# Identity products and batch-norm moments at the end of a two-layer sequence kernel

## Chip, cores and metric

The kernel runs on one core of a Trainium2 chip. The metric is the device time of one execution in microseconds; the profile's times are counted from the start of its span, and engines are named as the profile names them: PE (matrix products), PEld (its weight loads), DVE (vector), ACT (scalar activations), POOL (general), SP (which issues most DMAs).

## What is computed

Sixteen sequences of 256 tokens and 256 features go through an attention-like layer and a feed-forward layer; each ends in a residual sum and a layer norm. What the change touches is the second norm:

```python
def _layernorm(x, axis=-1, eps=1e-05):
    m = jnp.mean(x, axis=axis, keepdims=True)
    v = jnp.var(x, axis=axis, keepdims=True)
    return (x - m) / jnp.sqrt(v + eps)
...
h = silu(x @ w_gate) * (x @ w_up)          # 256 -> 1024
h_sparse = keep the two largest |h| of every four
return h_sparse @ w_down                   # 1024 -> 256
...
x = _layernorm(x + _L0_ffn_ref(x, ...), axis=-1)
```

## The kernel before

The 4096 tokens are cut into 8 chunks of 512 (`CHUNKS`), a chunk into 4 token tiles of 128 (`NT`). Every engine has one queue of instructions written out by hand, in order, and semaphores tie the queues together. The feed-forward layer of a chunk has two groups of four 128-wide blocks; for each block PE makes gate and up products (`gate_up`), ACT takes the silu (`silu`) and the magnitude (`magnitude`), DVE multiplies (`times_up`), and once a group is whole DVE finds the kept members (`pair_up` to `select`). ACT and DVE split the result into a high and a low part (`hs_high`, `hs_low`, `end_high`, `end_low`), and PE multiplies it with the down weights, three products for each tile and block (`down`, L1163 to L1165). The down products of a chunk gather in two PSUM banks, two tiles in each: `ps_y`, and for the last chunk `ps_a`.

The norm of a chunk then goes over four engines. DVE adds the normed input x1 to the PSUM tile, writes the sum over x1 and gathers the row sums (`residual2`, L745). POOL turns these into the negative mean (`mean`, L319). ACT squares the deviations with a running sum (`squares2`, L493). POOL makes the reciprocal deviation with a power of -0.5 and the shift (`deviation`, L324 to L328), and ACT and POOL each norm half of the tiles (`norm2`, L499 and L377). SP stores the chunk.

Chunks overlap: the second group's down products and the norm of chunk p = c - 1 lie in the turn of chunk c. The last turn (`last_turn` of ACT and DVE, `last_turn_end` of PE) has chunk 6 as p and chunk 7 as c. There the second group of chunk 7 is selected in two token halves (`end_group(c, part)`, L862 to L877), each followed by its `end_high` and `end_low`, so that PE can begin with the first two tiles. On ACT `end_high` stands behind a wait for all of chunk 6's down products, since both use the same buffer. DVE's `residual2(6)` comes only after both halves of chunk 7, and `residual2(7)` waits for POOL's mean of chunk 6. POOL, with nothing to do in the last turn until then, norms chunk 6 and chunk 7 one after the other. SP stores chunk 6 whole and chunk 7 in two halves.

Of the kernel before, what the change touches and what calls it, by code (L numbers as in the profile page):

```python
# [15 lines left out]
P = 128  # L16
# [17 lines left out]
def seq_postln_kernel(nc, x, x_t, w_qk, w_vg, w_o, w_gu, w_down, columns, out):  # L34
# [5 lines left out]
    with ExitStack() as ctx:  # L40
# [84 lines left out]
                        for w in (hs_h, hs_l))  # L125
        moments = sb("moments", [P, NT, 6], F32)
        meanvar = sb("meanvar", [P, NT, 2], F32)
        early = sb("early", [NK, 8], F32)

        ps_g = [psum(f"ps_g{k}") for k in range(2)]  # L130
# [11 lines left out]
        whi, wlo, wlo_pool = sem("whi"), sem("wlo"), sem("wlo_pool")  # L142
        dup_hi, dup_lo = sem("dup_hi"), sem("dup_lo")
        part_done, part_hi, part_lo = sem("part_done"), sem("part_hi"), sem("part_lo")
        moment_step, early_done = sem("moment_step"), sem("early_done")
        wd_hi, wd_lo = sem("wd_hi"), sem("wd_lo")

# [32 lines left out]
        @block.sync  # L180
        def _(sp):
            def load_x(n):
                sp.dma_start(xin[n % 2][:], x_v[n]).then_inc(x_loaded[n % 2], 16)

            def load_xT(n):
                for k in range(KT):
                    sp.dma_start(xT_in[n % 2][:, k].rearrange("p (b t) -> p b t", b=CB),
                                 xt_v[n][:, k]).then_inc(xT_loaded[n % 2][k], 16)

            def copy(dst, src, done):  # L190
                sp.dma_start(dst.bitcast(F32), src.bitcast(F32)).then_inc(done, 16)

            def stack_q(n):
                copy(qdup[0:D], qk0[0:D], stacked_q0)
                copy(qdup[D:P], qk0[0:D], stacked_q0)

            def stack(n):
                sp.wait_ge(qk_lo, n * 2 - 1)
                stack_q(n)
                copy(kst[0][0:D], qk0[D:P, 1], stacked_q0)  # L200
                copy(kst[0][D:P], qk0[D:P, 0], stacked_q0)
                sp.wait_ge(qk_lo, n * 2)
                stack_k12(n)

            def stack_k12(n):
                copy(kst[1][0:D], k12[0:D, 0], stacked_12)
                copy(kst[1][D:P], k12[0:D, 1], stacked_12)
                copy(kst[2][0:D], k12[D:P, 1], stacked_12)
                copy(kst[2][D:P], k12[D:P, 0], stacked_12)

            def store_y(c):
                sp.wait_ge(y_ready, c * NT + NT)
                sp.dma_start(out_v[c], x1[c % 2][:]).then_inc(y_stored[c % 2], 16)

            sp.dma_start(cols[:], columns).then_inc(small_in, 16)
            load_xT(0)
            sp.wait_ge(const_set, 1)
            sp.dma_start(powers_dram[:, 0:P], zeros[:]).then_inc(powers_out, 16)
            sp.wait_ge(dpow_ready, 1)
            sp.dma_start(powers_dram[:, P:P + POW].rearrange("k (p j) -> p k j", p=P), dpow[:]).then_inc(powers_out, 16)  # L220
            sp.wait_ge(powers_out, 32)
            for part, width in ((slice(0, P), P), (slice(P, SC), T)):
                sp.dma_start(wmask[:, :, part],
                             bass.AP(tensor=powers_dram.tensor, offset=powers_dram.offset,
                                     ap=[[1, P], [POW + P, NK], [1, width]])).then_inc(mask_in, 16)
            load_xT(1)
            sp.dma_start(wo_raw, w_o).then_inc(wo_in, 16)
            load_gate_up(sp, 0)
            load_x(0)
            load_gate_up(sp, 1)  # L230
            sp.wait_ge(s_done, HEADS)
            stack(1)
            load_x(1)
            sp.dma_start(wd_raw[0], w_down[0]).then_inc(wd_in[0], 16)
            sp.wait_ge(xT_lo, 2 * KT)
            sp.dma_start(wd_raw[1], w_down[1]).then_inc(wd_in[1], 16)
            load_xT(2)

            def turn(c):
                n = c + 1  # L240
                load_xT(n + 2)
                store_y(c - 1)
                stack(n + 1)
                sp.wait_ge(x1_ready, n * NT + NT)
                load_x(n + 2)

            sp.wait_ge(wd_lo, NG)
            load_xT(3)
            sp.wait_ge(x1_ready, NT)
            load_x(2)  # L250
            stack(2)
            sp.wait_ge(x1_ready, 2 * NT)
            load_x(3)
            for c in range(1, CHUNKS - 3):
                turn(c)
            store_y(CHUNKS - 4)
            stack(CHUNKS - 1)
            for c in range(CHUNKS - 3, CHUNKS - 1):
                store_y(c)
            c = CHUNKS - 1  # L260
            for part in range(2):
                tiles = slice(2 * part, 2 * part + 2)
                if part == 0:
                    sp.wait_ge(y_ready, c * NT + NT // 2)
                else:
                    sp.wait_ge(y_end_ready, NT // 2)
                sp.dma_start(out_v[c][:, tiles], x1[c % 2][:, tiles]).then_inc(y_stored[c % 2], 16)
            sp.wait_ge(y_stored[0], 16 * (CHUNKS // 2))
            sp.wait_ge(y_stored[1], 16 * (CHUNKS // 2 + 1))
# [3 lines left out]
        def _(pool):  # L273
# [134 lines left out]
                hs_low(CHUNKS - 2, 1, k)  # L408
            stats2(CHUNKS - 2)

            halves = (slice(0, NT // 2), slice(NT // 2, NT))
            pool.wait_ge(shift2_ready, CHUNKS - 1)
            for half in halves:
                mean2(CHUNKS - 1, half)
            norm2(CHUNKS - 2, POOL_TILES)
            pool.wait_ge(y_ready, (CHUNKS - 1) * NT)
            for part, half in enumerate(halves):
                deviation2(CHUNKS - 1, half, part)
                norm2(CHUNKS - 1, (half.stop - 1,), part)


        @block.scalar
        def _(act):
# [61 lines left out]
            def end_high(c, part, k):  # L485
                m, cols = slice(2 * k, 2 * k + 2), slice(part * T, (part + 1) * T)
                act.wait_ge(hs_ready, c * 4 + (2 + 2 * part + k + 1))
                high(hs_h[1][:, m, cols], h[1][:, m, cols], hs_hi)

            def squares(c, r, nmean, nmean_ready, ssq, ssq_done, tiles=range(NT), part=0):  # L490
                act.wait_ge(nmean_ready, c + (1 + part))
# [100 lines left out]
            def last_turn(c):  # L592
                p = c - 1
                silu(c, 0, 0)
                magnitude(c, 0, 0)
                silu(c, 0, 1)
                hs_high(p, 1, 0)
                magnitude(c, 0, 1)
                silu(c, 0, 2)
                hs_high(p, 1, 1)  # L600
                magnitude(c, 0, 2)
                silu(c, 0, 3)
                magnitude(c, 0, 3)
                silu(c, 1, 0)
                silu(c, 1, 1)
                magnitude(c, 1, 0)
                silu(c, 1, 2)
                magnitude(c, 1, 1)
                silu(c, 1, 3)
                magnitude(c, 1, 2)  # L610
                hs_high(c, 0, 0)
                magnitude(c, 1, 3)
                hs_high(c, 0, 1)
                act.wait_ge(y_done, c * PAIRS)
                for part in range(2):
                    for k in range(2):
                        end_high(c, part, k)
                squares2(p)
                norm2(p, ACT_TILES, 0)
                for part in range(2):  # L620
                    squares2(c, (2 * part, 2 * part + 1), part)
                for part in range(2):
                    norm2(c, (2 * part,), part)

            xT_high(0, (0,))
            act.wait_ge(wqk_in, 16)
# [35 lines left out]
        def _(dve):  # L662
# [217 lines left out]
            def end_low(c, part, k):  # L880
                m, cols = slice(2 * k, 2 * k + 2), slice(part * T, (part + 1) * T)
                dve.wait_ge(hs_hi, c * 4 + (2 + 2 * part + k + 1))
                low(hs_l[1][:, m, cols], h[1][:, m, cols], hs_h[1][:, m, cols], hs_lo)

            def last_turn(c):
                p = c - 1
                times_up(c, 0, 0)
# [21 lines left out]
                for part in range(2):  # L909
                    end_group(c, part)  # L910
                    for k in range(2):
                        end_low(c, part, k)
                residual2(p)
                dve.wait_ge(nmean2_ready, c)
                residual2(c, ps_a)

            def low_gate_up(g, w, k):
                dve.wait_ge(whi, 4 + (g * 2 + w) * KT + k)
# [107 lines left out]
        def _(pe):  # L1026
# [122 lines left out]
            def down(c, g, m, drained=True, banks=ps_y, tiles=range(NT)):  # L1149
# [7 lines left out]
                for t in tiles:  # L1157
                    cols = slice(t * P, (t + 1) * P)
                    dst = banks[t // 2][:, (t % 2) * V:(t % 2 + 1) * V]

                    opens = g == 0 and m == 0 and t % 2 == 0
                    closes = g == NG - 1 and m == GRP - 1
                    pe.matmul(dst, hs_h[g][:, m, cols], wd_h[:, g, j], start=opens, stop=False, skip_group_check=True)  # L1163
                    pe.matmul(dst, hs_h[g][:, m, cols], wd_l[:, g, j], start=False, stop=False, skip_group_check=True)  # L1164
# [41 lines left out]
            def first_turn():  # L1206
# [16 lines left out]
                    x1T(1, k)  # L1223
                down(0, 0, 3, False)

            def last_turn_end(c):

                for m in range(GRP):
                    gate_up(c, 1, m)
                for m in range(GRP):  # L1230
                    down(c - 1, 1, m)
                for m in range(GRP):
                    down(c, 0, m, False, ps_a)
                for part in range(2):
                    for m in range(GRP):
                        if m % 2 == 0:
                            pe.wait_ge(hs_lo, c * 4 + (2 + 2 * part + m // 2 + 1))
                        down(c, 1, m, False, ps_a, range(2 * part, 2 * part + 2))
# [87 lines left out]
```

## Time and profile before

| what | value |
|---|---|
| median of 3 runs | 433.59 us (432.05 to 435.57) |
| the profiled execution, its own time | 432.21 us |
| its span | 430.4 us |
| PE busy | 402.8 us (94%) |
| DVE busy | 323.7 us (75%) |
| ACT busy | 196.8 us (46%) |
| POOL busy | 142.9 us (33%) |

The span is the profiler's window from the first to the last instruction; the execution's own time is 1.8 us longer. Busy time of pipelined instructions overlaps, so the distance from one start to the next says what an instruction costs in a row of equal ones; the duration says when its result is there.

### The profile page before, as it was taken

The numbers are of one execution on the slowest core, as the hardware profiler recorded it, in microseconds if no ns is written. First come the engines' busy times: TensorE is split into PE (matmuls) and PEld (weight loads), VectorE is DVE, ScalarE is ACT, GpSimd is POOL, SyncE is SP. The second block draws the span as 40 slices with busy tenths as digits, with TensorE's granted clock in tenths as the row PEclk, the third lists the DMA queues.
The fourth block names the chain that finished last, engine by engine and source line by source line (L and its number), as shares of the span: only waits on it lengthen the run. The fifth ranks groups of instructions, "written<-read, shape, count | busy, mean of one in ns | idle before, by whom it ended". The sixth has DMA issues, their size and how long they took to land.

```text
span 430.4 us, 6618 instructions
## 1 busy us (share of the span) xinstructions
PE 402.8 (94%) x2499; PEld 357.0 (83%) x2503; DVE 323.7 (75%) x565; ACT 196.8 (46%) x401; POOL 142.9 (33%) x203
## 2 busy tenths in 40 slices
PE   6997997999999999999999999999999999899960
PEld 3887885889988898989989898989889898788960
DVE  2576359995888779796888679796888679579980
ACT  4531444742383507742383507642383506554334
POOL 2308300504271316405271316405271316431005
PEclk9997899899999999999999999999999999999995
DMA  2957000190016100360015200340015000100002
GB/s 97 319 134 222 0 0 2 51 256 11 2 50 152 68 2 0 88 184 1 2 49 126 96 2 0 93 129 2 2 49 123 0 2 0 50 0 2 1 2 97
DMA packets 19974, 26.53 MB, mean 62 GB/s; under 512 B 2147, under 2 KB 15462, under 8 KB 19942
## 3 DMA queue, kind: packets, MB, share of 16 engines
q1 hardware_dynamic: 19654, 25.64, 20.6%
q8 instruction: 20, 0.33, 0.3%
q10 hardware_dynamic: 288, 0.46, 0.3%
q14 instruction: 12, 0.10, 0.1%
HBM read 12.72 MB, written 4.20 MB: 39 GB/s over the span
## 4 chain that ended last, share of the span: by engine, by line
PE 77%; DVE 12%; POOL 4%; ACT 3%; issue 2%; DMA 1%; POOLq 0%; SPq 0%; DVEq 0%; ACTq 0%
PE ps_g L1030 6%; PE ps_g L1032 6%; PE ps_g L1031 6%; PE ps_u L1030 6%; PE ps_y L1163 6%; PE ps_u L1032 6%; PE ps_u L1031 6%; PE ps_y L1164 5%; PE ps_y L1165 5%; PE ps_a L1080 4%; PE ps_a L1032 3%; PE ps_a L1031 3%; PE ps_a L1030 3%; PE ps_a L1098 2%; PE ps_a L1097 2%
## 5 line engine op out<-in xcount | busy, mean ns | idle before, releaser
L473 ACT ACTIVATE sil_all<-ps_g 128x512 f32<-128x512 f32 x64 | 37.9, 592 | 101.6 <-PE ps_g L1032 101.3
L1163 PE MATMUL ps_y<-wd_h,hs_h 128*128 128x256 f32 x224 | 65.7, 294 | 3.7 <-DVE hs_l L664 3.7
L765 DVE TENSOR_TENSOR h_all<-sil_all,ps_u 128x512 f32<-128x512 f32 x64 | 43.8, 684 | 28.5 <-PE ps_u L1032 24.5
L1164 PE MATMUL ps_y<-wd_l,hs_h 128*128 128x256 f32 x224 | 63.6, 284 | 0.0
L1165 PE MATMUL ps_y<-wd_h,hs_l 128*128 128x256 f32 x224 | 63.5, 283 | 0.0
L479 ACT ACTIVATE habs<-h_all 128x512 f32<-128x512 f32 x64 | 40.0, 626 | 31.4 <-DVE h_all L765 29.1
L1030 PE MATMUL ps_g<-x1T_h,wgu_h 128*128 128x512 f32 x128 | 52.1, 407 | 0.0
L1030 PE MATMUL ps_u<-x1T_h,wgu_h 128*128 128x512 f32 x128 | 50.8, 397 | 0.0
L1032 PE MATMUL ps_g<-x1T_h,wgu_l 128*128 128x512 f32 x128 | 50.6, 395 | 0.0
L1032 PE MATMUL ps_u<-x1T_h,wgu_l 128*128 128x512 f32 x128 | 50.5, 394 | 0.0
L1031 PE MATMUL ps_u<-x1T_l,wgu_h 128*128 128x512 f32 x128 | 50.5, 394 | 0.0
L1031 PE MATMUL ps_g<-x1T_l,wgu_h 128*128 128x512 f32 x128 | 50.4, 394 | 0.0
L425 ACT ACTIVATE hs_h<-h_all 128x1024 fp32r<-128x1024 f32 (+1 forms) x34 | 34.1, 1008 | 34.8 <-DVE h_all L798 23.0
L1163 PEld LDWEIGHTS ps_y<-wd_h,hs_h 128*128 128x128 f32 x224 | 43.0, 192 | 4.6 <-issue 4.1
L1164 PEld LDWEIGHTS ps_y<-wd_l,hs_h 128*128 128x128 f32 x224 | 43.0, 192 | 0.6
L1165 PEld LDWEIGHTS ps_y<-wd_h,hs_l 128*128 128x128 f32 x224 | 42.9, 191 | 0.0
L664 DVE TENSOR_TENSOR hs_l<-h_all,hs_h 128x1024 fp32r<-128x1024 f32 (+1 forms) x32 | 36.2, 1154 | 3.7 <-ACT hs_h L425 3.6
L294 POOL TENSOR_TENSOR zexp<-v_sb,zmax 128x12 f32<-128x12 f32 x8 | 1.6, 206 | 109.7 <-DVE zmax L692 109.7
L699 DVE TENSOR_TENSOR sw<-ps_a,wmask 128x384 f32<-128x384 f32 x36 | 20.0, 554 | 14.7 <-PE ps_a L1080 14.7
L1032 PEld LDWEIGHTS ps_u<-x1T_h,wgu_l 128*128 128x128 f32 x128 | 24.1, 188 | 5.6
L1032 PEld LDWEIGHTS ps_g<-x1T_h,wgu_l 128*128 128x128 f32 x128 | 24.1, 188 | 5.7
L1031 PEld LDWEIGHTS ps_u<-x1T_l,wgu_h 128*128 128x128 f32 x128 | 24.1, 188 | 5.2
(204 smaller groups left out, 997.6 us busy)
## 6 DMA issues: line engine op xcount, KB each, us to landing
xT_in<-in_x_t SPq DMA_DIRECT2D x16, 256.0 KB, 4.3
xin<-in_x SPq DMA_DIRECT2D x8, 512.0 KB, 4.0
qdup<-qk SPq DMA_DIRECT2D x14, 256.0 KB, 3.9
kst<-k SPq DMA_DIRECT2D x28, 128.0 KB, 2.8
out_y<-x SPq DMA_DIRECT2D x7, 512.0 KB, 2.9
h_all<-in_w_gu SPq DMA_DIRECT2D x4, 512.0 KB, 8.4
kst<-qk SPq DMA_DIRECT2D x14, 128.0 KB, 3.8
x<-in_w_down SPq DMA_DIRECT2D x1, 512.0 KB, 4.7
```

The costliest lines, as they stand in the source:

```text
L425: act.activation(dst, src, ACT.Copy).then_inc(signal, 1)
L473: act.activation(sil[m % 2], ps_g[m % 2][:], ACT.Silu).then_inc(sil_ready, 1)
L479: act.activation(habs[:, m], h[g][:, m], ACT.Abs).then_inc(abs_ready, 1)
L664: dve.tensor_tensor(dst, src, high_part.bitcast(F32), ALU.subtract).then_inc(signal, 1)
L699: dve.tensor_tensor(sw[u % 2][:], bank[:, 0:SC], wmask[:, u % NK, ::-1], ALU.mult).then_inc(masked, 1)
L765: dve.tensor_tensor(h[g][:, m], sil[m % 2], ps_u[m % 2][:], ALU.mult).then_inc(h_ready, 1)
L1030: pe.matmul(dst, wh, xh, start=first, stop=False)
L1031: pe.matmul(dst, wh, xl, start=False, stop=False)
L1032: return pe.matmul(dst, wl, xh, start=False, stop=last)
L1163: pe.matmul(dst, hs_h[g][:, m, cols], wd_h[:, g, j], start=opens, stop=False, skip_group_check=True)
L1164: pe.matmul(dst, hs_h[g][:, m, cols], wd_l[:, g, j], start=False, stop=False, skip_group_check=True)
L1165: mm = pe.matmul(dst, hs_l[g][:, m, cols], wd_h[:, g, j], start=False, stop=closes, skip_group_check=True)
```

## The change

PE adds x1 into the PSUM banks of chunks 6 and 7 by multiplying with the identity matrix `ident`: four products of 128x256 with both operands in F32 ahead of `down(6, 1)`, and four ahead of `down(7, 0)`, which open the banks in place of the first down product. For chunk 6, ACT copies the finished PSUM tiles to x1 with a running sum (`gather`), in place of DVE's `residual2`; the other steps of its norm stay, but ACT and POOL meet them earlier in their queues, between and behind the two halves of chunk 7's `end_high`. For chunk 7, DVE takes the moments of each tile from PSUM (`bn_stats`, `bn_aggr`), POOL adds the constant and takes the power for two tiles at a time, and DVE norms from PSUM (`end_norm`), half by half. SP waits for the halves of chunk 7 by `y_end_ready` alone.

```diff
@@ POOL
-            halves = (slice(0, NT // 2), slice(NT // 2, NT))
-            pool.wait_ge(shift2_ready, CHUNKS - 1)
-            for half in halves:
-                mean2(CHUNKS - 1, half)
             norm2(CHUNKS - 2, POOL_TILES)
-            pool.wait_ge(y_ready, (CHUNKS - 1) * NT)
-            for part, half in enumerate(halves):
-                deviation2(CHUNKS - 1, half, part)
-                norm2(CHUNKS - 1, (half.stop - 1,), part)
+            for part in range(2):
+                tiles = slice(2 * part, 2 * part + 2)
+                pool.wait_ge(end_mean, 2 * part + 2)
+                pool.nop(nofuse=True)
+                pool.tensor_scalar(end_rstd[:, tiles], meanvar[:, tiles, 1], EPS, None, ALU.add).then_inc(end_step, 1)
+                pool.wait_ge(end_step, 2 * part + 1)
+                pool.tensor_tensor(end_rstd[:, tiles], end_rstd[:, tiles], mhalf[:, tiles], ALU.pow).then_inc(end_step, 1)
@@ ACT
+            def gather(c, tiles):
+                for t in tiles:
+                    act.activation(x1[c % 2][:, t], ps_y[t // 2][:, (t % 2) * V:(t % 2 + 1) * V], ACT.Copy,
+                                   accum_out=sum2[:, t:t + 1]).then_inc(res2, 1)
@@ ACT last_turn
                 act.wait_ge(y_done, c * PAIRS)
-                for part in range(2):
-                    for k in range(2):
-                        end_high(c, part, k)
+                gather(p, (0, 1))
+                for k in range(2):
+                    end_high(c, 0, k)
+                gather(p, (2, 3))
                 squares2(p)
+                for k in range(2):
+                    end_high(c, 1, k)
                 norm2(p, ACT_TILES, 0)
-                for part in range(2):
-                    squares2(c, (2 * part, 2 * part + 1), part)
-                for part in range(2):
-                    norm2(c, (2 * part,), part)
@@ DVE
+            def end_moment(c, part):
+                dve.wait_ge(y_done, c * PAIRS + part + 1)
+                for t in (2 * part, 2 * part + 1):
+                    dve.bn_stats(moments[:, t], ps_a[part][:, (t % 2) * V:(t % 2 + 1) * V]).then_inc(end_moments, 1)
+                for t in (2 * part, 2 * part + 1):
+                    dve.wait_ge(end_moments, t + 1)
+                    dve.bn_aggr(meanvar[:, t], moments[:, t]).then_inc(end_mean, 1)
+
+            def end_norm(part):
+                dve.wait_ge(end_mean, 2 * part + 2)
+                dve.wait_ge(end_step, 2 * part + 2)
+                for t in (2 * part, 2 * part + 1):
+                    dve.tensor_scalar(x1[1][:, t], ps_a[part][:, (t % 2) * V:(t % 2 + 1) * V], meanvar[:, t, 0:1],
+                                      end_rstd[:, t:t + 1], ALU.subtract,
+                                      ALU.mult).then_inc(y_end_ready, 1)
@@ DVE last_turn
-                residual2(p)
-                dve.wait_ge(nmean2_ready, c)
-                residual2(c, ps_a)
+                end_moment(c, 0)
+                end_norm(0)
+                end_moment(c, 1)
+                end_norm(1)
@@ PE
-                    opens = g == 0 and m == 0 and t % 2 == 0
+                    opens = g == 0 and m == 0 and t % 2 == 0 and banks is ps_y
...
+            def add_x1(c, banks, opens):
+                for t in range(NT):
+                    pe.matmul(banks[t // 2][:, (t % 2) * V:(t % 2 + 1) * V], ident[:], x1[c % 2][:, t],
+                              start=opens and t % 2 == 0, stop=False, skip_group_check=True)
...
+                add_x1(c - 1, ps_y, False)
                 for m in range(GRP):
                     down(c - 1, 1, m)
+                add_x1(c, ps_a, True)
                 for m in range(GRP):
                     down(c, 0, m, False, ps_a)
```

## Rows read from the trace of the kernel before

**Rows 1.** The chain that ended last, from 412 us on: start, us, what.
```profile
415.77 1.47 DVE x L745 x8
...
422.62 0.99 ACT square L493 x4
...
423.74 0.20 POOL rstd L324
...
424.02 0.73 POOL rstd L326
...
425.19 0.55 POOL x L377
```

**Rows 2.** Timeline of PE in the last turn: start, us, engine, line, operation, tiles, shape, count.
```profile
403.87 0.28 PE L1165 MATMUL ps_y<-wd_h,hs_l 128*128 128x256 f32 x1
...
412.40 0.28 PE L1165 MATMUL ps_a<-wd_h,hs_l 128*128 128x256 f32 x1
415.31 0.39 PE L1163 MATMUL ps_a<-wd_h,hs_h 128*128 128x256 f32 x1 [2.63 <-DVE hs_l L664]
...
418.14 0.28 PE L1165 MATMUL ps_a<-wd_h,hs_l 128*128 128x256 f32 x1
```

**Rows 3.** Timeline of ACT in the last turn.
```profile
407.38 1.18 ACT L425 ACTIVATE hs_h<-h_all 128x512 fp32r<-128x512 f32 x2 [5.88 <-DVE h_all L877]
413.90 1.23 ACT L425 ACTIVATE hs_h<-h_all 128x512 fp32r<-128x512 f32 x2 [5.34 <-DVE h_all L877]
...
418.17 0.49 ACT L493 ACTIVATE square<-x,nmean 128x256 bf16<-128x256 f32 x1
418.57 0.19 ACT L493 ACTIVATION_READ_ACCUMULATOR square<-x,nmean 128x1 f32 x1
```

**Rows 4.** Timeline of DVE in the last turn.
```profile
414.56 1.29 DVE L664 TENSOR_TENSOR hs_l<-h_all,hs_h 128x512 fp32r<-128x512 f32 x2
```

**Rows 5.** Timeline of SP's queue at the end.
```profile
427.83 0.37 SPq L267 DMA_DIRECT2D out_y<-x  x1
```

**Rows 6.** Timeline of PE and PEld: F32 operands, two earlier stretches (the second PE alone).
```profile
349.14 0.30 PEld L1097 LDWEIGHTS ps_a<-v_sb,sw 128*128 128x128 f32 x2
349.19 0.39 PE L1097 MATMUL ps_a<-v_sb,sw 128*128 128x64 f32 x2
...
349.42 0.28 PE L1098 MATMUL ps_a<-v_sb,sw 128*128 128x64 f32 x1
...
373.60 1.09 PE L1036 MATMUL ps_a<-ident,x 128*128 128x128 f32 x8 [1.82 <-POOL x L369]
374.45 0.37 PE L1163 MATMUL ps_y<-wd_h,hs_h 128*128 128x256 f32 x1
```

**Rows 7.** Timeline of PE from 40.5 us on, where its granted clock is the lower one.
```profile
40.97 0.64 PE L1097 MATMUL ps_g<-v_sb,sw 128*128 128x64 f32 x2
41.40 0.63 PE L1098 MATMUL ps_g<-v_sb,sw 128*128 128x64 f32 x2
```

**Rows 8.** Timeline of DVE in the first norm, which uses batch-norm moments.
```profile
35.02 0.74 DVE L715 BATCH_NORM_STATS2 moments<-xin 128x6 f32<-128x256 f32 x2
35.68 0.36 DVE L720 BATCH_NORM_AGGREGATE meanvar<-moments 128x2 f32<-128x6 f32 x4
...
38.83 1.15 DVE L728 TENSOR_SCALAR x<-xin,nmean,rstd 128x256 f32<-128x256 f32 x3 [1.65 <-POOL rstd L349]
```

**Rows 9.** One line's instructions over the whole run, ns min/median/max: two of POOL, one of DVE.
```profile
L324 POOL TENSOR_SCALAR rstd<-ssq x16: 191/198/1310, 76.9 to 425.8; 128x4 f32<-128x4 f32 x14, 128x2 f32<-128x2 f32 x2
...
L326 POOL TENSOR_TENSOR rstd<-rstd,mhalf x16: 695/1034/1889, 77.2 to 426.1; 128x4 f32<-128x4 f32 x14, 128x2 f32<-128x2 f32 x2
...
L773 DVE TENSOR_TENSOR hi_p<-habs x15: 1215/1224/1357, 61.4 to 388.8; 128x1024 f32<-128x1024 f32 x15
```

**Rows 10.** Windows: busy time of each engine, granted clock (PEclk), DMA share, GB/s.
```profile
38.60:45.00 6.40, 6.40 (x30) 5.84 (x29) 2.64 (x6) 0.95 (x2) 5.97 (x6) 0.50 0.25 88
...
412.70:415.30 2.60, 0.00 (x0) 0.00 (x0) 2.50 (x6) 1.23 (x2) 0.00 (x0) 1.00 0.00 0
```

More of the change, by code:

```diff
@@ L127, in seq_postln_kernel @@
         meanvar = sb("meanvar", [P, NT, 2], F32)
+        end_rstd = sb("end_rstd", [P, NT], F32)
         early = sb("early", [NK, 8], F32)
@@ L144, in seq_postln_kernel @@
         part_done, part_hi, part_lo = sem("part_done"), sem("part_hi"), sem("part_lo")
+        end_moments, end_mean, end_step = sem("end_moments"), sem("end_mean"), sem("end_step")
         moment_step, early_done = sem("moment_step"), sem("early_done")
@@ L262, in _ @@
                 tiles = slice(2 * part, 2 * part + 2)
[L263 to L266, printed above, removed]
+                sp.wait_ge(y_end_ready, (part + 1) * NT // 2)
                 sp.dma_start(out_v[c][:, tiles], x1[c % 2][:, tiles]).then_inc(y_stored[c % 2], 16)
```

## Prediction

> **What bounds the kernel now.** I read the chain that ended last first, then each engine's timeline behind 397 us, then the lines with F32 operands. PE bounds the run up to the last turn: it is busy 94% of the span. Past 412 us it no longer does. The chain [rows 1] leaves PE and goes through DVE, POOL, ACT, POOL, ACT and POOL in turn, one short instruction waiting for the other. PE itself waits 2.63 us for the low part of the last tokens' members and has its last product at 418.42 (418.14 and 0.28) [rows 2]; SP issues the last store only at 427.83 [rows 5]. So 9.4 us pass in which PE has nothing left, and 2.57 us more until the span's end at 430.4, which belong to the last store and which the change leaves as they are. In these 9.4 us the norm of chunk 6 comes first, although its products were ready at 404.15 (403.87 and 0.28) [rows 2]: DVE takes them up only at 415.77, behind both halves of chunk 7 [rows 1, 4]. Then ACT's and POOL's passes over chunk 7 follow. What the change is worth is how much earlier that last store is issued.
>
> **What PE gains and what it costs.** Eight products with the identity are added, and each comes out as two records if it behaves as the plain F32 product of L1097, which one row counts x2 [rows 6]. No such product with 256 columns is in the trace, so I bound it. From below: the F32 transposes with `ident`, one record each, eight from 373.60 to the next line at 374.45, 0.106 for 128 columns [rows 6]; that is 0.21 for one pass of 256 columns, and 0.43 for two. From above: a 64-column F32 product takes 0.23 from 349.19 to 349.42 [rows 6], four times that is 0.92. The smaller columns pay for weight loads that can't hide behind so short a stream: a load starts at 349.14, and the product that uses it 0.05 later. Two passes of 0.21 with 0.05 each in front would be 0.53. I take 0.5, near the two middle values, and keep 0.21 and 0.92 as the ends. Eight cost 4.0 us on PE's queue, all ahead of the last products.
>
> PE had 2.63 us of idle time there, so 1.4 us are not covered. Chunk 6's banks are complete at 404.15 + 2.0 = 406.15. The first two tiles of chunk 7, done at 412.68 before (412.40 and 0.28) [rows 2], are done at 416.7. The last 24 products follow without a gap, since their low parts are there at 415.85 (414.56 and 1.29) [rows 4]; they took 3.1 us from 415.31 to 418.42, with a slow first one, so some 3.0 now, and end at 419.5, 1.1 later than before.
>
> **ACT.** The two gathers stand where ACT already waits for chunk 6, and ahead of `end_high` of the first half, on which DVE's `end_low` and then its second `end_group` depend. A square with a running sum starts every 0.49 and its sum takes 0.19 [rows 3]; two copies with a sum thus take 1.17, from 406.15 to 407.3. `end_high` started at 407.38 [rows 3]: covered by a hair, and at 0.53 a product some 0.2 late. If a copy from PSUM with a sum cost 0.3 more or less than a square from SBUF, that would be 0.6 late or nothing gained; I take the square's price. The second pair of gathers runs from 408.56 to 409.7 and the squares of chunk 6 after POOL's mean, at about 410 to 412, all in the 5.34 us that ACT waited before the second `end_high` at 413.90 [rows 3]. Behind that, ACT norms two tiles of chunk 6.
>
> **POOL and SP.** POOL's steps for chunk 6 (mean, constant, power, shift, two tiles) come at 409.7 to about 415.5 in place of 417 to 423. All are ahead of its new work for chunk 7 in its queue, which is wanted at 417.6, so they are hidden if they are no more than two us late. SP then issues chunk 6's store near 416.5, before both halves, in the same order as now and further apart; that costs nothing.
>
> **DVE and the last norm.** Taken away are `residual2` of both chunks, eight instructions of which four (1.47 us [rows 1]) stood between 415.77 and the mean of chunk 6. DVE is free at 415.85 [rows 4] and waits for the first half's products until 416.7. Then for each half: two `bn_stats` 0.74, two `bn_aggr` about 0.2 (four took 0.36), POOL's constant and power, and two norms with two scalars, about 0.8 (three took 1.15) [rows 8]. POOL's part has rows of this shape: 0.20 and 0.73, with 0.1 between them [rows 1]; with some 0.15 ahead of it, as between the squares' end (422.62 and 0.99) and 423.74 [rows 1], that is about 1.2 with the way back to DVE. A half thus takes 0.74 + 0.2 + 1.2 + 0.8 = 2.9 us. That `bn_stats` and the norm read PSUM here instead of SBUF I price at nothing; DVE's sums from PSUM (1.47 for four) start as closely as the statistics do, and an end of 0.1 more or less an instruction would move the result by 0.8 at most.
>
> The first half is normed at 416.7 + 2.9 = 419.6. Behind DVE's wait for POOL in `end_norm(0)` stand the statistics of the second half, but their products come only at 419.5, so the wait costs 0.1. The second half ends at 419.6 + 2.9 = 422.5, and SP issues the last store there instead of at 427.83.
>
> **The sum.** 427.83 - 422.5 = 5.3 us less. The profiled execution took 432.21 us against a median of 433.59 us in three runs; it would become 426.9, and the median 428.3. What is late next: PE, by what the identity products take beyond its idle time, and behind it the two serial halves. Each 0.1 us on an identity product moves the end by 0.8 once it is over about 0.4. Below that DVE's 415.85 holds: 415.85 + 5.8 = 421.65, a saving of 6.2 (427.4), which is the lower end. At 0.92 PE ends at 422.9, the last norm at 425.8, and the saving is 2.0 (431.6).
>
> **Rivals.** *The port between POOL and DVE.* POOL's steps for chunk 6 now lie beside DVE's selection of the second half, which is on the path. POOL's rows show that it suffers there: the constant usually takes 0.20 and up to 1.31, the power 1.03 and up to 1.89 [rows 9]. DVE hardly shows it: a line with 15 instructions is at most 0.13 over its median [rows 9]. Were DVE held for as long as POOL works (0.2 + 0.2 + 1.05 + 0.2 + two tiles of 0.55 [rows 1, 9], 2.8 us), it would be free at 418.65, and two halves later it is 424.45; the saving is 3.4. If instead POOL's mean can't get in until DVE stops at 414.5, ACT's squares stand in front of `end_high` of the second half until 417, DVE ends its low part at 418.9, and the end is 424.7, a saving of 3.1. Both give about 430.4. The Trainium skill, page "SBUF — State Buffer", section "SBUF: two separate sides", says that DVE operations with two SBUF inputs and POOL operations take a shared port pair as an exclusive lock for the whole instruction, and that the other fully blocks. POOL's longest rows agree; the 0.13 on DVE does not speak for a cost of that size on its side, so this stays a rival, at 0.14.
>
> *A dear identity product.* At the upper end, 0.92, the saving is 2.0: 431.6. The stream in the transposes speaks against it, the price for small columns for it: 0.08.
>
> *Slower.* The same place with one more factor: in the stretch at the lower granted clock, 0.50, a 64-column product takes 0.43 (40.97 to 41.40) [rows 7, 10]. If the identity products cost four times that, 1.72, the end moves by 8 x (1.72 - 0.5) = 9.8 us against the saving of 5.3: 4.5 slower, 438.1. It decides from 0.5 + 5.3/8 = 1.2 us a product. Against it: the clock stayed at 1.00 even while PE stood idle from 412.7 to 415.3 [rows 10], and the change fills that hole. 0.04.
>
> *The change doesn't free the end*, for instance as SP's or POOL's queue still holds the last store: then 433.6. Nothing in the order speaks for it: 0.04.
>
> **How the numbers follow.** The forecast, 427.4 to 429.3 around 428.3, has 0.70, the port 0.14, the dear product 0.08, slower 0.04, no effect 0.04. About 1% (4.3 us) is what a measurement of this kernel can tell from no change, and the forecast of 5.3 is not far over it, so a little of its chance falls within: faster by over 1% 0.68, within 1% 0.28, slower by over 1% 0.04. The range from 426.0 to 431.7 takes in the forecast with the spread of the runs (the fastest was 1.5 below the median), the port and the dear product.
>
> **What would show it.** PE without a gap between the halves of chunk 7, its last product near 419.5 and identity records in pairs of about 0.25 each; `end_high` of the first half still at 407.4 and of the second at 413.9; DVE's low parts done by 416; chunk 6 stored near 416.5; two halves of 2.9 us and the last store issued near 422.5. It is wrong if DVE's selection behind 409 gets longer or waits for ACT, if an identity product is far from 0.5, or if a half takes much more than 2.9.

## The result, and the profile after

The changed kernel took 426.98 us in the median of 4 runs (426.37 to 428.21), the kernel before 433.48: a ratio of 0.9851, 95% interval 0.9819 to 0.9883, so 1.5% faster. The profiled execution took 426.37 us, with a span of 424.5. Three more comparisons of the same two kernels gave 0.9898 (0.9872 to 0.9924), 0.9854 (0.9821 to 0.9887) and 0.9903 (0.9870 to 0.9936): gains of 6.5, 4.5, 6.6 and 5.0 us.

The chain that ended last, from 415 us on (start, us, what; it answers to [rows 1]):

```profile
415.29 0.14 PE ps_a L1184
415.45 0.76 DVE moments L890 x2
416.21 0.23 DVE meanvar L893 x2
416.59 0.24 POOL end_rstd L415
416.91 0.73 POOL end_rstd L417
417.74 1.00 DVE x L899 x2
418.74 0.67 DVE moments L890 x2
419.41 0.23 DVE meanvar L893 x2
419.79 0.23 POOL end_rstd L415
...
420.92 0.54 DVE x L899
```

ACT is gone from the end, and so is chunk 6: what follows PE is two halves of chunk 7, each moments, POOL's two steps, norm. PE's timeline, which answers to [rows 2]:

```profile
397.47 1.89 PE L1247 MATMUL ps_y<-x,ident 128*128 128x256 f32 x8
399.00 0.47 PE L1182 MATMUL ps_y<-wd_h,hs_h 128*128 128x256 f32 x1
...
404.88 1.89 PE L1247 MATMUL ps_a<-x,ident 128*128 128x256 f32 x8
...
415.13 0.29 PE L1184 MATMUL ps_a<-wd_h,hs_l 128*128 128x256 f32 x1
415.25 0.28 PE L1182 MATMUL ps_a<-wd_h,hs_h 128*128 128x256 f32 x1
...
418.01 0.28 PE L1184 MATMUL ps_a<-wd_h,hs_l 128*128 128x256 f32 x1
```

The four identity products of a chunk are eight records, and the hole of 2.63 us is filled: the second half's products start 0.12 behind the first half's last one. ACT's timeline (beside [rows 3]) and POOL's:

```profile
405.08 0.38 ACT L490 ACTIVATE x<-ps_y 128x256 f32<-128x256 f32 x1 [4.43 <-PE ps_y L1184]
...
405.46 0.38 ACT L490 ACTIVATE x<-ps_y 128x256 f32<-128x256 f32 x1
...
406.47 1.24 ACT L423 ACTIVATE hs_h<-h_all 128x512 fp32r<-128x512 f32 x2 [0.55 <-DVE h_all L879]
...
412.99 1.24 ACT L423 ACTIVATE hs_h<-h_all 128x512 fp32r<-128x512 f32 x2 [1.76 <-DVE h_all L879]
```

```profile
408.59 0.53 POOL L318 TENSOR_SCALAR nmean<-sum 128x4 f32<-128x4 f32 x1 [20.41 <-ACT x L490]
...
413.80 2.04 POOL L376 TENSOR_SCALAR x<-x,rstd,shift 128x256 f32<-128x256 f32 x2 [0.18 <-POOL shift L327]
416.59 0.23 POOL L415 TENSOR_SCALAR end_rstd<-meanvar 128x2 f32<-128x2 f32 x1 [0.75 <-DVE meanvar L893]
```

Both pairs of high parts still wait for DVE last, so the gathers and squares hide; POOL is idle again for 0.75 us before the first half asks for it. DVE's timeline (beside [rows 4]), then SP's queue (beside [rows 5]):

```profile
397.74 0.69 DVE L767 TENSOR_TENSOR h_all<-sil_all,ps_u 128x512 f32<-128x512 f32 x1
...
413.66 1.29 DVE L666 TENSOR_TENSOR hs_l<-h_all,hs_h 128x512 fp32r<-128x512 f32 x2
415.45 0.76 DVE L890 BATCH_NORM_STATS2 moments<-ps_a 128x6 f32<-128x256 f32 x2 [0.50 <-PE ps_a L1184]
```

```profile
415.87 0.38 SPq L215 DMA_DIRECT2D out_y<-x  x1
...
421.94 0.37 SPq L266 DMA_DIRECT2D out_y<-x  x1
```

**A measure that leaves out the start.** The last gate and up product on DVE, shown here at 397.74, is at 398.59 before. From it to the issue of the last store it is 421.94 - 397.74 = 24.2 us, against 427.83 - 398.59 = 29.2. I call this the last turn: it is 5.04 us shorter. The other 0.85 us of the profiles' 5.89 were gained before the change has done anything. The first product of chunk 1 on DVE, of the kernel before and of the changed kernel:

```profile
92.78 0.68 DVE L765 TENSOR_TENSOR h_all<-sil_all,ps_u 128x512 f32<-128x512 f32 x1
```

```profile
91.91 0.68 DVE L767 TENSOR_TENSOR h_all<-sil_all,ps_u 128x512 f32<-128x512 f32 x1
```

That is 0.87 apart, and 305.8 us later in both the last product follows. The difference goes with where PE's granted clock was at the lower of its two levels (0.50, 1.2 GHz) in the first 80 us. In the kernel before it was so from 38.6 to 45 [rows 10] and once more at about 76 to 79 (0.76 on average from 73 to 80); in the changed kernel only from about 73 to 80 (windows with the granted clock third from the end):

```profile
30.00:50.00 20.00, 15.05 (x108) 13.59 (x109) 12.43 (x33) 6.20 (x11) 12.94 (x17) 1.00 0.49 147
73.00:80.00 7.00, 5.92 (x26) 5.86 (x27) 6.49 (x8) 6.21 (x16) 4.79 (x4) 0.51 0.00 0
```

What PE did ahead of the first stretch was nearly the same in both: idle for 1.97 us until 36.76 before, for 2.00 us until 36.67 in the changed kernel, then short products; the clock fell in one and stayed in the other. The same holds over the 14 traces here: the first product of chunk 1 starts at 91.9 to 92.1 in the five with one stretch (from about 73 on), at 92.6 to 92.8 in the three with stretches from about 38 and 76, and at 93.8 to 94.2 in the six with stretches from about 36 and 77, whichever kernel it is.

### The profile page after: what moved, and what is told of

It reads as the page before. It is cut to its first block, busy times and chain, and to the rows that moved or that the text cites. A ratio compares the mean times of both kernels' runs of the same rounds, so it can differ in the third digit from the quotient of the medians.

```text
span 424.5 us, 6634 instructions
## 1 busy us (share of the span) xinstructions
PE 404.5 (95%) x2515; PEld 358.3 (84%) x2519; DVE 324.5 (76%) x561; ACT 195.0 (46%) x399; POOL 142.8 (34%) x197
## 4 chain that ended last, share of the span: by engine, by line
PE 84%; DVE 8%; POOL 3%; ACT 2%; issue 1%; DMA 1%; POOLq 0%; DVEq 0%; SPq 0%
PE ps_g L1049 7%; PE ps_g L1051 7%; PE ps_g L1050 7%; PE ps_y L1182 6%; PE ps_u L1049 6%; PE ps_u L1051 6%; PE ps_u L1050 6%; PE ps_y L1184 6%; PE ps_y L1183 6%; PE ps_a L1099 4%; PE ps_a L1051 3%; PE ps_a L1049 3%; PE ps_a L1050 3%; PE ps_a L1117 2%; PE ps_a L1116 2%; PE ps_a L1055 2%
```

## The experiments

My theory was the prediction's: the last turn gets shorter because chunk 6's norm leaves the end and chunk 7's halves are serial but short; the identity products mostly fill a hole, PE's idle time; POOL doesn't hold DVE. The rivals were identity products that cost in full, moments that gain all, and the port, which means that POOL and DVE hold each other up at SBUF. Each ratio below is to runs of the kernel before taken beside it, whose medians went from 432.18 to 433.58; so medians of different rows compare less well than last turns.

| kernel | last turn, us | median, us (runs) | ratio to before (95%) |
|---|---|---|---|
| before | 29.24 | 433.48 (4) | |
| changed | 24.20 | 426.98 (4) | 0.9851 (0.9819 to 0.9883) |
| no identity products | 23.61 | 427.14 (4) | 0.9848 (0.9811 to 0.9886) |
| identity products twice | 27.64 | 431.56 (10) | 0.9952 (0.9920 to 0.9985) |
| chunk 6's part alone | 25.14 | 429.22 (4) | 0.9900 (0.9857 to 0.9943) |
| chunk 7's part alone | 26.11 | 431.65 (10) | 0.9959 (0.9925 to 0.9992) |
| POOL load, two inputs | 27.88 | 432.74 (10) | 1.0005 (0.9982 to 1.0029) |
| POOL load, one input | 25.19 | 429.81 (6) | 0.9902 (0.9867 to 0.9938) |
| ACT's square root | 23.16, 22.88 | 427.79 (6), 426.48 (6) | 0.9888 (0.9863 to 0.9913), 0.9852 (0.9811 to 0.9892) |
| the same, POOL adds chunk 6 | 25.93 | 429.84 (12) | 0.9938 (0.9913 to 0.9964) |

**No identity products.** Edit against the changed kernel:

```diff
-                    opens = g == 0 and m == 0 and t % 2 == 0 and banks is ps_y
+                    opens = g == 0 and m == 0 and t % 2 == 0
-                add_x1(c - 1, ps_y, False)
-                add_x1(c, ps_a, True)
```

> The changed kernel without its eight identity products, so x1 is left out of the last two chunks' sums. Measured from DVE's last product of gate and up to the issue of the last store, the changed kernel takes 24.2 us (397.74 to 421.94). Theory (the products lie mostly in PE's idle time and only 0.5 us of them reaches the path, because DVE is busy with the low parts until 414.95 and began its statistics at 415.45): 23.7 us, with PE idle again before the last half; DVE begins the statistics right behind its low parts. Rival (the eight products are on the path in full, 8 x 0.43): 20.8 us.

Measured: 23.61 (399.64 to 423.25). PE, then DVE:

```profile
416.30 0.39 PE L1182 MATMUL ps_a<-wd_h,hs_h 128*128 128x256 f32 x1 [2.56 <-DVE hs_l L666]
```

```profile
415.55 1.29 DVE L666 TENSOR_TENSOR hs_l<-h_all,hs_h 128x512 fp32r<-128x512 f32 x2
416.76 0.75 DVE L890 BATCH_NORM_STATS2 moments<-ps_a 128x6 f32<-128x256 f32 x2
```

PE's hole is back, and DVE's statistics follow its low parts without a wait. The eight products, 3.4 us of PE, cost 0.6 us of the end.

**Identity products twice.**

```diff
                 add_x1(c - 1, ps_y, False)
+                add_x1(c - 1, ps_y, False)
...
                 add_x1(c, ps_a, True)
+                add_x1(c, ps_a, False)
```

> The changed kernel with each of the eight identity products issued twice, so that x1 counts twice in the last two chunks. Theory (past the point where PE is the last to arrive, all of a further cost is on the path): 24.2 + 8 x 0.43 = 27.6 us from DVE's last product of gate and up to the last store's issue, ACT's first pair of high parts up to 1.1 us later because the gathers wait 1.7 us longer. Rival (other slack takes part of it): under 27 us.

Measured: 27.64 (397.74 to 425.38). DVE now waits 2.88 us for PE:

```profile
418.88 0.76 DVE L890 BATCH_NORM_STATS2 moments<-ps_a 128x6 f32<-128x256 f32 x2 [2.88 <-PE ps_a L1184]
```

The same eight products cost 3.44 us once PE is the last to arrive: 0.43 each, all of it on the path. The two runs show the knee: 0.6 for the first eight, 3.4 for the next.

**Chunk 6's part alone.** Edit against the kernel before (`gather` and `add_x1` as in the change):

```diff
@@ PE last_turn_end
+                add_x1(c - 1, ps_y, False)
                 for m in range(GRP):
                     down(c - 1, 1, m)
@@ ACT last_turn
-                for part in range(2):
-                    for k in range(2):
-                        end_high(c, part, k)
+                gather(p, (0, 1))
+                for k in range(2):
+                    end_high(c, 0, k)
+                gather(p, (2, 3))
                 squares2(p)
+                for k in range(2):
+                    end_high(c, 1, k)
                 norm2(p, ACT_TILES, 0)
@@ DVE last_turn
-                residual2(p)
@@ POOL
-            pool.wait_ge(shift2_ready, CHUNKS - 1)
+            norm2(CHUNKS - 2, POOL_TILES)
             for half in halves:
                 mean2(CHUNKS - 1, half)
-            norm2(CHUNKS - 2, POOL_TILES)
```

> The kernel before with chunk 6's part alone: four identity products, ACT's gathers, chunk 6's norm early; chunk 7 keeps the sum on DVE, squares on ACT and the norm on ACT and POOL. Before it is 29.2 us from DVE's last product of gate and up to the last store, changed 24.2. Theory (most of the gain is that chunk 6's norm no longer stands ahead of chunk 7's): 25.2 us, some 4 of the 5 gained. Rival (the moments and the norm from PSUM are what gains): 28 us or more.

Measured: 25.14 (399.71 to 424.85), 4.1 of the 5.0 us. DVE's sums of chunk 7's first two tiles follow its low parts at once, those of the last two wait 1.91 us for PE, and POOL and ACT finish the norm behind them. The last store is issued at:

```profile
424.85 0.37 SPq L267 DMA_DIRECT2D out_y<-x  x1
```

**Chunk 7's part alone.** Edit against the changed kernel:

```diff
-                add_x1(c - 1, ps_y, False)
@@ ACT: no gather; both pairs of end_high, then squares2(p), norm2(p, ACT_TILES, 0)
@@ DVE
+                residual2(p)
                 end_moment(c, 0)
@@ POOL: the steps of each half as in the change, in this order
-            stats2(CHUNKS - 2)
...
+            mean2(CHUNKS - 2)
+            end_step_of(0)
+            deviation2(CHUNKS - 2)
+            end_step_of(1)
+            norm2(CHUNKS - 2, POOL_TILES)
```

> The changed kernel with chunk 7's part alone: identity products, moments and norm from PSUM for chunk 7; chunk 6 is summed by DVE after both halves, as before, with POOL's steps for it between those of the two halves. Theory (chunk 6's sums, squares and deviation still stand at the end): 26 us from DVE's last product of gate and up to the last store, about 3 of the 5 gained because the two chunks' serial steps now lie beside each other. Rival (the moments gain all): 24.5 us.

Measured: 26.11 (399.71 to 425.82), 3.1 us. In the span it gains less, since chunk 6's store now goes out just ahead of the halves:

```profile
424.85 0.38 SPq L215 DMA_DIRECT2D out_y<-x  x1
...
425.82 0.98 SPq L266 DMA_DIRECT2D out_y<-x  x1
```

From the last issue to the span's end it is 429.8 - 425.82 = 4.0 us instead of 2.6. The two parts overlap (4.1 and 3.1 for 5.0 together): both shorten the same serial chain, chunk 6's part by taking chunk 6 out of it, chunk 7's part by letting the two chunks' steps lie beside each other. Both rivals, "the moments gain all" and "28 us or more" for chunk 6 alone, fall.

**POOL load, two inputs.** Edit against the changed kernel, on POOL ahead of chunk 6's steps (`gated_512` stands for 512 columns of a tile that is free by then; casts of the type are left out):

```diff
+            pool.wait_ge(hs_ready, (CHUNKS - 1) * 4 + 2)
+            pool.nop(nofuse=True)
+            for k in range(4):
+                if k:
+                    pool.wait_ge(load_step, k)
+                pool.tensor_tensor(gated_512, wgu_h[:, 0, 0, 0], wgu_l[:, 0, 0, 0], ALU.subtract).then_inc(load_step, 1)
             stats2(CHUNKS - 2)
```

> The changed kernel with four needless POOL subtractions of 128x512 from two SBUF tiles, 1.27 us each when alone, from the time on at which DVE has selected chunk 7's first group, beside DVE's low parts and first selection. Theory (POOL waits for DVE, DVE hardly for POOL): 24.2 us from DVE's last product of gate and up to the last store's issue, POOL's rows up to twice as long, DVE's rows as before. Rival (each holds the other for the whole instruction): DVE's rows grow by up to 5 us in sum, and the end comes 3 to 5 us later.

Measured: 27.88 (398.45 to 426.33), 3.7 us more. My theory falls. DVE's rows in that stretch:

```profile
400.19 3.45 DVE L674 TENSOR_TENSOR hs_l<-h_all,hs_h 128x1024 fp32r<-128x1024 f32 x2
403.56 1.77 DVE L872 TENSOR_TENSOR hi_p<-habs 128x512 f32<-128x512 f32 x1
405.25 1.76 DVE L873 TENSOR_TENSOR first_wins<-habs 128x512 bf16<-128x512 f32 x1
406.93 1.77 DVE L874 TENSOR_TENSOR habs<-habs 128x512 f32<-128x512 f32 x1
408.73 0.43 DVE L876 TENSOR_TENSOR both<-habs,hi_p 128x256 bf16<-128x256 f32 x1
```

Three instructions that take 0.68 in the changed kernel take 1.77, and the pair of low parts 3.45 for 2.44: 4.3 us in sum, which is 3.7 at the end. POOL's four took 7.73 us together, against 1.28 each for the same shape in the changed kernel (`wgu_l`, L359):

```profile
400.42 7.73 POOL L414 TENSOR_TENSOR gated<-wgu_h,wgu_l 128x512 f32<-128x512 f32 x4 [11.49 <-DVE h_all L808]
```

The two engines held each other. The Trainium skill, page "SBUF — State Buffer", section "SBUF: two separate sides", says that POOL's instructions and DVE's with two SBUF inputs share a port pair as an exclusive lock: whichever starts first has it for its whole length, and the other fully blocks. The trace comes near it: beside four POOL instructions of 1.28, 5.1 us in sum, DVE lost 4.3.

**POOL load, one input.** As before, with a product and a sum with constants:

```diff
-                pool.tensor_tensor(gated_512, wgu_h[:, 0, 0, 0], wgu_l[:, 0, 0, 0], ALU.subtract).then_inc(load_step, 1)
+                pool.tensor_scalar(gated_512, wgu_h[:, 0, 0, 0], 2.0, 1.0, ALU.mult, ALU.add).then_inc(load_step, 1)
```

> As the kernel with four needless POOL subtractions from two SBUF tiles, which held DVE for 1.0 to 1.1 us each and moved the end by 3.7 us, but each POOL instruction reads one SBUF tile (a product and a sum with constants). Theory (only a POOL instruction with two SBUF inputs holds DVE; POOL's norm of chunk 6 with one input ran beside DVE's selection without a longer row of DVE): 24.2 us from DVE's last product of gate and up to the last store's issue, DVE's rows as in the changed kernel. Rival (any POOL instruction of this size holds DVE for its length): the four add up to 0.5 us each to DVE's rows, and the end comes 1.5 us or more later.

Measured: 25.19 (397.75 to 422.94), 1.0 us more. The rival's rows, though not its 1.5 us:

```profile
402.18 1.09 DVE L872 TENSOR_TENSOR hi_p<-habs 128x512 f32<-128x512 f32 x1
403.20 1.09 DVE L873 TENSOR_TENSOR first_wins<-habs 128x512 bf16<-128x512 f32 x1
404.21 1.09 DVE L874 TENSOR_TENSOR habs<-habs 128x512 f32<-128x512 f32 x1
```

One-input work on POOL holds DVE too, 0.41 on each of the three instructions, and 0.33 on the low parts: 1.56 in sum, of which 0.50 is the wait for PE that DVE has in the changed kernel and no longer here. This is less than a lock for the whole length: POOL's norm of 128x256, half the size, already takes 0.55 (median), and DVE lost 0.41. Here the measurement decides: DVE was held, and not for the whole length of POOL's instructions. Why POOL's tiles in the changed kernel were the side that waited (2.04 for two, against a median of 0.55 for one) stays open.

**ACT's square root.** Edit against the changed kernel: POOL's two steps for each half become

```diff
@@ ACT, behind norm2(p, ACT_TILES, 0); the first one asks for the table
+                act.activation(table[:], eps[:], ACT.Sqrt).then_inc(end_step, 1)
+                for part in range(2):
+                    tiles = slice(2 * part, 2 * part + 2)
+                    act.wait_ge(end_mean, 2 * part + 2)
+                    act.activation(end_rstd[:, tiles], meanvar[:, tiles, 1], ACT.Sqrt, bias=eps[:, 0:1]).then_inc(end_step, 1)
@@ DVE end_norm
...
+                dve.reciprocal(end_rstd[:, tiles], end_rstd[:, tiles]).then_inc(end_recip, 1)
```

> The changed kernel with the reciprocal deviation of chunk 7 made by ACT's square root and DVE's reciprocal instead of POOL's sum and power; ACT's function is asked for once ahead of time so that its table is there. Theory (DVE's wait of 1.3 us for POOL in each half falls to about 0.5, and then PE's last product binds the second half): 23.1 us from DVE's last product of gate and up to the last store's issue, 1.1 less than the changed kernel. Rival (ACT's way takes as long, or the table is loaded late): 24.2 us or more.

Measured: 23.16, 1.0 less. The second half's rows of DVE, then ACT's with the table:

```profile
419.81 0.30 DVE L896 BATCH_NORM_AGGREGATE meanvar<-moments 128x2 f32<-128x6 f32 x2
420.47 0.17 DVE L901 RECIPROCAL end_rstd<-end_rstd 128x2 f32<-128x2 f32 x1 [0.36 <-ACT end_rstd L628]
```

```profile
416.05 1.28 ACT L624 ACT_TABLE_LOAD   x1
...
420.14 0.29 ACT L628 ACTIVATE end_rstd<-meanvar,eps 128x2 f32<-128x2 f32 x1 [2.42 <-DVE meanvar L896]
```

The table's load ended at 417.33, behind the first half's moments, so DVE waited 0.53 for ACT there and 0.36 in the second half, against 1.3 for POOL. The medians (427.79 here, 427.69 for the changed kernel beside it) show nothing of the 1.0 us, so both kernels ran again.

> The kernel with ACT's square root again, beside the changed kernel on the same chip. Theory (the last turn is 1.0 us shorter, 23.2 against 24.2, and the start's spread of 2 us hid it): the same 23.2 us in the profile, and 1 us less than the changed kernel in the medians if the runs are enough. Rival (something outside the last turn takes it back): the same median as the changed kernel at the same granted clock.

> The changed kernel for comparison with the kernel with ACT's square root: 24.2 us from DVE's last product of gate and up to the last store's issue; 4.5 to 6 us below the kernel before.

Measured: 22.88 against 24.15 in the profiles, 426.48 against 426.84 us in the medians. Over all runs (12 and 24) the lowest are 425.89 and 426.31 and the medians 427.07 and 428.25. In two profiles the last turn is 1.0 to 1.3 us shorter; how much of it reaches the whole time isn't settled against a start that varies more. The second profile also had the lower clock for some 3 us at about 375, so its last gate and up product came at 399.72 although chunk 1 began at 91.97; the last turn leaves that out.

**POOL adds chunk 6.** As the kernel with ACT's square root, but:

```diff
@@ PE
-                add_x1(c - 1, ps_y, False)
@@ ACT gather: into xin[0] instead of x1[0]
@@ POOL
+            for t in range(NT):
+                pool.wait_ge(res2, c * NT + t + 1)
+                pool.tensor_tensor(x1[c % 2][:, t], xin[c % 2][:, t], x1[c % 2][:, t], ALU.add).then_inc(x1_added, 1)
             stats2(c)
```

> As the kernel with ACT's square root, and PE's identity products for chunk 6 are replaced by four additions on POOL, from what ACT has copied out of PSUM; the row sums leave out x1, whose rows sum to zero but for rounding. Theory (1.73 us less on PE's queue, POOL has room, DVE is not held): 22.2 us from DVE's last product of gate and up to the last store's issue. Rival (the port: POOL's additions come late beside DVE's selection, ACT's squares stand in front of the second high parts, or DVE is held): 23 us or more.

Measured: 25.93, 2.8 worse than ACT's square root with PE's products. Most of it is the port again, in the second selection (0.54 on each of two instructions) and 0.95 before it:

```profile
411.68 1.22 DVE L876 TENSOR_TENSOR hi_p<-habs 128x512 f32<-128x512 f32 x1
412.82 1.22 DVE L877 TENSOR_TENSOR first_wins<-habs 128x512 bf16<-128x512 f32 x1
...
421.68 0.17 DVE L910 RECIPROCAL end_rstd<-end_rstd 128x2 f32<-128x2 f32 x1 [1.43 <-ACT end_rstd L637]
...
423.48 0.76 DVE L902 BATCH_NORM_STATS2 moments<-ps_a 128x6 f32<-128x256 f32 x2 [0.60 <-PE ps_a L1198]
```

Counted from the turn's start and against the first profile with ACT's square root, DVE's statistics begin 1.5 us later (19.17 against 17.71). 0.9 more is DVE's longer wait for ACT, whose rows stand 2.0 us behind with DVE's, and whose table is loaded last. The other 0.4 is PE's clock, and not the port. PE stood idle for 2.85 us, and then the granted clock was 0.50, the lower level, from 418.8 to 422.2; the down products came every 0.21 instead of 0.12, and DVE waited for them:

```profile
418.81 0.58 PE L1196 MATMUL ps_a<-wd_h,hs_h 128*128 128x256 f32 x1 [2.85 <-DVE hs_l L678]
...
421.11 0.41 PE L1197 MATMUL ps_a<-wd_l,hs_h 128*128 128x256 f32 x1
```

It is the only profile in which the clock fell while the last turn still had products to make. After holes of 2.63 us (the kernel before), 2.56 (no identity products) and 3.31 (POOL load, two inputs) it stayed at 1.00.

**The changed kernel again.**

> The changed kernel once more. Theory (the 0.85 us that the profiled run was ahead before the last turn came from where the lower clock fell in the first 80 us, not from the change): 24.2 us from DVE's last product of gate and up to the last store's issue again, while that product itself may start anywhere from 397.7 to 399.7; a gain of 5 to 5.5 us on average over many runs. Rival (the change makes the start faster too): the product starts at 397.7 again and the gain stays 6.5.

> The changed kernel a last time, for the part of the gain that lies ahead of the last turn. So far the medians gained 6.5, 4.5 and 6.6 us where the last turn is 5.0 us shorter. Theory (the start's spread is chance): a gain of about 5 us in the median, the last turn 24.2 us. Rival (the changed kernel's start is about a microsecond faster on average): 6 us or more.

Measured, with the run beside ACT's square root: last turns of 24.18, 24.15 and 24.20; the last gate and up product at 397.89, 399.79 and 399.73; gains of 4.5, 6.6 and 5.0 us. So the start isn't faster by rule; 5 us are the change's, and the rest of single comparisons goes with the start. Over all runs (24 of the changed kernel, 72 of the kernel before) the means differ by 5.4 us, 4.8 to 6.0 with 95% if the runs are independent. The 5.0 of the last turn lie inside; whether the start is a few tenths faster on average is not settled.

## Why the prediction came out as it did

The time and its direction came as forecast: 428.3 was predicted, within 426.0 to 431.7. Point by point, in the times of the last turn (0.85 added to those of the changed profile to set them beside the kernel before):

- *The saving at the end.* 5.3 predicted, 5.04 measured. The path is the one that was forecast: chunk 6's norm gone from the end, PE the last to arrive, then two serial halves. That the size is so near is partly luck, since two missed sizes of opposite sign nearly cancel.
- *The identity product.* Sized at 0.5, between two bounds; it measured 0.43, shown twice (3.44 us for eight more products, and eight records in 1.7 us, from 397.47 to the second down product at 399.31 less 0.12 for the first). The lower of the two middle values, two passes at the transposes' pace [rows 6], was right, and the separate price of the weight loads was the part that was too much. PE's last product ended at 418.29, or 419.14, against 419.5, and the first half began at 415.45, or 416.30, against 416.7: 0.4 early.
- *ACT's margin.* "By a hair" was wrong in size: a copy from PSUM with a sum starts every 0.38, not 0.49 as the square, and ACT stood idle for 0.55 us before the high parts. (The "some 0.2 late" was also a slip: with 0.53 a product its own numbers give 407.44 against 407.38, 0.06 late.) The doubled products show what it hides: 1.7 us later, DVE's low parts waited 1.14.
- *A half of the norm.* Sized at 2.9, it took 3.2 to 3.3 (415.45 to 418.65, and 418.65 to 421.94). The terms that failed are the norm and POOL's way: the norm takes 0.54 here, two of them 1.00, where I had 0.8 from rows of SBUF [rows 8]; POOL's way took 1.31 of DVE's idle time for 1.2. Reading PSUM was priced at nothing. That held for the statistics (0.76 for two, 0.74 in [rows 8]) and not for the norm, whose operation and scalars differ as well; which of these makes it longer no run shows. Twice 0.3 to 0.4 too little, against 0.4 too much at the first half's start, makes the 0.3 by which the saving fell short.
- *The port.* The outcome was right, the reason was not. DVE's stretch from the second selection to the last low part is 6.60 us (408.35 to 414.95) against 6.59 before, so nothing was lost there. But "DVE hardly shows it", from 0.13 over a median [rows 9], was read from rows in which POOL's large instructions rarely met DVE's two-input ones: of the 15 rows of L773 one lies beside POOL's tiles of 128x256 (at 79.46, when POOL waited and DVE did not), one beside the end of a large subtraction of POOL (at 388.79, the 0.13), the others beside small instructions or none. The loads show rows of DVE that are 0.41 and 1.09 us longer beside POOL's.
- *The clock.* Of the two reasons given against the lower clock one holds: the hole is filled, and the last turn stayed at 1.00 in all four profiles of the changed kernel. The other, that the clock had stayed at 1.00 in the hole before, was one trace's: with POOL's additions it fell behind a hole of 2.85 us.
- *The median.* It lay 1.3 below the forecast, although the last turn gained 0.3 less than forecast. That is luck of the start, 0.85 in the profiles, whose spread I had put into the range from the runs; the mechanism has no share in it.
- *SP and POOL.* Chunk 6's store at 415.87, or 416.72 (416.5 predicted), and POOL idle before the first half asks: as said. POOL's two tiles took 2.04 instead of 1.1; the slack took it up.

## What to carry to other kernels

When the engine that bounds the run has finished, the end is a chain of short instructions over several engines: take another chunk's chain out of it first (4.1 of 5.0 us here), and only then shorten the links. Work put into a bounding engine's last hole is nearly free until that engine arrives last, and dear from then on: 0.6 us for eight products, then 3.4 for the next eight. Before putting POOL beside DVE on the path, load POOL in an experiment; a calm row doesn't show what the port costs.

## What the runs showed of the hardware

- The place of the lower clock (0.50) in the first 80 us differed between executions of the same kernel, and with it the same code ended by up to 2 us earlier or later (the last gate and up product between 397.7 and 399.8 in four profiles of the changed kernel), as much as many edits are worth.
- After PE had been idle for 2.85 us its clock was 0.50 for 3.4 us in one profile; after 2.63, 2.56 and 3.31 us in three others it stayed at 1.00. A hole that is harmless in one profile needn't be so in the next.
- An F32 product with the identity, 128x256, takes 0.43 us as two records; a down product of the same size, one record, starts every 0.12.
- POOL's instructions over 128x512 made DVE's two-input ones over 128x512 longer by 0.41 us with one SBUF input and by 1.09 us with two.
- In the one profile in which three stores were issued within a microsecond, the way from the last issue to the end was 4.0 us instead of 2.6.
